# Eight PSUM banks dealt out anew in an attention loop: three for row maxima, three single ones for transposed scores

## The chip, the cores and the metric

The program runs on one core of a Trainium2 chip. The metric is the device time of one execution in microseconds, the median of three runs. One more execution was recorded by the hardware profiler; the rows shown in this document come from it.

## What is computed

One pre-norm transformer layer on x of shape (4, 512, 128), in float32: attention with 16 heads of 8 dimensions in which the values are the keys, then a mixture of experts (8 experts, 2 for each token, hidden width 512).

```python
n = layernorm(x)
q, k = n @ Wq + bq, n @ Wk + bk          # heads of 8 columns, v = k
x = x + softmax(q @ k.T * 128 ** -0.5) @ v
n = layernorm(x)
gate = softmax(n @ w_gate.T)             # the two largest per token: weights cw
x = x + sum(cw[e] * (gelu(n @ W1[e] + b1[e]) @ W2[e] + b2[e]) for e in top2)
```

## The kernel before

The kernel writes each engine's queue by hand: one function per engine (`pe`, `act`, `dve`, `pool`, `sp`), semaphores between them, and every engine does its instructions strictly in the order in which they are written. Nothing reorders them at run time.

The work goes batch by batch (b = 0 to 3). Attention of a batch has 16 slots: slot s = 4 g + c is a group g of 4 heads and a block c of 128 keys. After the last batch follows the expert stage (46 blocks of 128 token rows), in which TensorE's matmuls `up` and `down` follow one another.

Attention needs two kinds of score matmul, both with 512 output columns, the size of one PSUM bank:

- *Row maxima.* `score_max(b, m)` computes tile m = 4 h + t (head h, 128 queries, all 512 keys) into an SM bank, and VectorE's `row_max` reduces it to a negated maximum per query (L855), which goes into column 24 of `q_aug`. 64 tiles per batch, about four per slot; they run 16 tiles ahead of the slot that needs them. Two SM banks alternate, so tile m waits until the maximum of tile m-2 is taken (`sm_max`).
- *Transposed scores.* When the 16 tiles of a head group are done, `turn_qr` transposes the queries with their maxima into MISC, and ScalarE's `take_qr` copies them into `qT1` (L641). Then `score_pair` computes 128 keys by 512 queries for two heads into one half of ST (four banks, L1241), ScalarE's `weights` takes the exponential of the pair, 1,024 columns in one instruction (L753), and TensorE's `values` multiplies the four heads' exponentials with the values into AV (L1253), one slot later. `exp_done` counts pairs; pair n waits until pair n-2 is read.

PSUM's eight banks are SM (2), ST (4), AV (1) and MISC (1). MISC is a single bank that all small jobs share in a fixed order (`misc_order`): transposes of x and of the output, projections, turned keys and queries, router logits.

In a slot TensorE's order is:

```python
for bb, m in sm[0:1]: score_max(bb, m)
if s < 4 * G: score_pair(b, s, 0)
for bb, m in sm[1:2]: score_max(bb, m)
if s < 4 * G: score_pair(b, s, 1)
for bb, m in sm[2:3]: score_max(bb, m)
# the slot's MISC job, then values of the slot before,
# then turn_qr if a head group opens next, then sm[3:]
```

ScalarE's order in a slot is: the exponentials, copies out of MISC, then work that is placed in certain slots (the hi parts of the next batch's q, k and v, LayerNorm's `ln_apply`, in batch 0 the split of the expert weights `split_w1`), then in every fourth slot the copy of AV (`take_av`, L745). VectorE's order is: row maxima, between them router and LayerNorm work that `between` places, and the MISC jobs that fall to it.

Before the first slot, the first 16 row-maximum tiles of batch 0 are computed in pairs in ST (`first_score_max`, L1221, and `first_row_max`, L862).

Of the kernel before, what the change touches and what calls it, by code (L numbers as in the profile page):

```python
# [20 lines left out]
def preln_attention_moe(nc, x, wq, bq, wk, bk, w_gate, W1, b1, W2, b2, out):  # L21
# [23 lines left out]
    with ExitStack() as ctx:  # L45
# [112 lines left out]
        SM = [psum(f"SM{i}", [P, N], F32) for i in range(2)]  # L158
        ST = psum("ST", [P, 2, 2, N], F32)
# [3 lines left out]
        SM16 = [s[:, :].bitcast(F16) for s in SM]  # L163
        ST16 = [ST[:, 1, i, :].bitcast(F16) for i in range(2)]

        UP = [ST[:, 0, i, :] for i in range(2)]
        Y = [ST[:, 1, i, :] for i in range(2)]

# [70 lines left out]
        PAIRS = G * 4 * 2  # L239
# [93 lines left out]
        def _(sp):  # L333
# [12 lines left out]
            def spread_k(b, n):  # L346

                if b <= 1:
                    sp.wait_ge(s_kTm, b + 1)
                else:  # L350
                    sp.wait_ge(exp_done, PAIRS * (b - 1))
                    sp.wait_ge(sm_max, SM_N * (b - 1))
                if b == 0:
                    sp.wait_ge(kT_done, n + 1)
                else:
                    sp.wait_ge(misc_free, misc_no["k", b, n] + 1)
                gs = slice(2 * n, 2 * n + 2)
                for j in range(4):
                    sp.dma_start(kTm[32 * j:32 * j + 32, b % 2, gs, j, :], kT[32 * j:32 * j + 32, gs, :]).then_inc(km_in[n], 16)
# [79 lines left out]
        def _(pool):  # L439
# [144 lines left out]
        def _(act):  # L584
# [18 lines left out]
            def first_kT(n):  # L603

                act.wait_ge(kT_full, n + 1)
                act.activation(kT[:, 2 * n:2 * n + 2, :].rearrange("p g n -> p (g n)"), SM16[n],
                               ACT.Copy).then_inc(kT_done, 1)
# [139 lines left out]
            def weights(b, s, pr):  # L747

                n = PAIRS * b + 2 * s + pr
                act.wait_ge(st_full, n + 1)  # L750
                if n >= 4:
                    act.wait_ge(av_step, (n - 4) // 2 + 1)
                act.activation(probs[:, n % 4, :, :], ST[:, n % 2, :, :], ACT.Exp, scale=SCALE).then_inc(exp_done, 1)  # L753

            for b in range(B):
                todo = blocks_after(b)
                for s in slots(b):
                    if s < 4 * G:
                        weights(b, s, 0)
                        weights(b, s, 1)  # L760
# [38 lines left out]
        def _(dve):  # L799
# [25 lines left out]
            def first_add_bias(n):  # L825

                dve.wait_ge(qk_full, n + 1)
                dve.tensor_tensor(qkf[:, 2 * n:2 * n + 2, :], SM[n][:, :].rearrange("p (t c) -> p t c", t=2),
                                  bqk[:, :].unsqueeze(1).broadcast_to([P, 2, 2 * C]), ALU.add).then_inc(qk_done, 1)
# [17 lines left out]
            def first_qT(n):  # L847

                dve.wait_ge(qT_full, n + 1)
                dve.tensor_copy(qT0[:, 0, 2 * n:2 * n + 2, :].rearrange("p g n -> p (g n)"), ST16[n]).then_inc(qT_done, 1)  # L850

            def row_max(b, m):

                dve.wait_ge(sm_full, SM_N * b + m + 1)
                dve.tensor_reduce(q_aug[:, b % 2, m % 4, m // 4, 24:25], SM[m % 2][:, :], AX.X, ALU.max,  # L855
                                  negate=True).then_inc(sm_max, 1)

            def first_row_max(m):
# [3 lines left out]
                dve.tensor_reduce(q_aug[:, 0, t:t + 2, m // 4, 24], ST[:, m // 2 % 2, :, :], AX.X, ALU.max,  # L862
                                  negate=True).then_inc(sm_max, 2)

            def first_xT():

                dve.wait_ge(xT_full, 1)
                dve.tensor_copy(xT[:, :], SM[0][:, :]).then_inc(xT_done, 1)
# [293 lines left out]
        def _(pe):  # L1162
# [32 lines left out]
            def score_max(b, m):  # L1195
# [7 lines left out]
                if SM_N * b + m >= LEAD + 2:  # L1203
                    pe.wait_ge(sm_max, SM_N * b + m - 1)
                h = m // 4
                pe.matmul(SM[m % 2][:, :], qT0[:, b % 2, h // 4, P * (m % 4):P * (m % 4) + P], kTm[:, b % 2, h // 4, h % 4, :],  # L1206
                          start=True, stop=True).then_inc(sm_full, 1)

            def first_score_max(m):
# [5 lines left out]
                if m == 2:  # L1215
                    pe.wait_ge(qT_done, 2)
                if m >= 4:
                    pe.wait_ge(sm_max, m - 2)
                rows_h = slice(32 * (m // 4), 32 * (m // 4) + 32)
                for t in (m % 4, m % 4 + 1):  # L1220
                    pe.matmul(ST[:, m // 2 % 2, t % 2, :], qT0[rows_h, 0, 0, P * t:P * t + P], kT[rows_h, 0, :],  # L1221
# [22 lines left out]

            def values(u):
# [5 lines left out]
                pe.wait_ge(exp_done, 2 * u + 2)  # L1251
# [127 lines left out]
            for n in range(2):  # L1379
                turn_k(0, n, SM16[n]).then_inc(kT_full, 1)  # L1380
            for n in range(2):
                turn_q(0, n, ST16[n]).then_inc(qT_full, 1)
# [5 lines left out]
            for b in range(B):  # L1388
# [22 lines left out]
                if b == B - 1:  # L1411
                    pe.wait_ge(exp_done, PAIRS * B)
# [30 lines left out]
```

## Time and profile before

| | |
|---|---|
| median of 3 runs | 385.55 us (384.42 to 386.39) |
| profiled execution | 384.67 us, its span 382.9 us |
| TensorE, VectorE, ScalarE, GpSimd busy | 85%, 68%, 64%, 36% of the span |
| mean granted TensorE clock | 0.949 |
| attention slots | from about 29 to 274 us |
| expert stage | from 274 to about 362 us |

The span runs from the first to the last instruction. Busy shares are means over stages with different limits. A matmul's recorded duration contains its way through the array, so matmuls that follow one another overlap in the records, and TensorE's busy time is more than the work it could not have done faster.

### The profile page before, as it was taken

The page shows a single profiled execution, that of the slowest core. Times are in us where ns is not written, and L with a number is a line of the kernel's source. Part 1 is how long each engine was busy: PE and PEld are TensorE (multiplying, and loading weights), DVE is VectorE, ACT ScalarE, POOL GpSimd, SP SyncE. Part 2 cuts the span into 40 slices and gives each one's busy share as a digit, 9 for nine tenths or more (in the row PEclk, how much of TensorE's full clock was granted, in tenths as well). Part 3 has the DMA queues.
Part 4 walks back from the last instruction along what each step waited for, and adds up shares of the span by engine and source line. Part 5 has one row for each costly group of instructions (what it writes and reads, how often), then busy time and mean ns, then how long its engine had stood idle before and what let it go on. Part 6 is the DMA issues. An engine that isn't in the chain of part 4 may idle for free.

```text
span 382.9 us, 7406 instructions
## 1 busy us (share of the span) xinstructions
PE 325.4 (85%) x2476; PEld 169.1 (44%) x2476; DVE 260.8 (68%) x665; ACT 245.5 (64%) x340; POOL 138.8 (36%) x154
## 2 busy tenths in 40 slices
PE   5777889799988989998898989999989999999800
PEld 2502323222322423342333322323579999999800
DVE  5496789577778789786689988785347644448204
ACT  1406868989859886657886566868857656555400
POOL 4993203212015105402200711103621777775550
PEclk9657999999999999999999999999999999999955
DMA  4989201100010100000110151000143778788114
GB/s 126 335 215 202 50 0 30 27 2 0 0 30 0 41 18 30 28 1 2 27 29 0 51 174 56 2 0 16 48 150 124 240 250 257 237 258 298 63 46 159
DMA packets 32839, 34.67 MB, mean 91 GB/s; under 512 B 3098, under 2 KB 23618, under 8 KB 32804
## 3 DMA queue, kind: packets, MB, share of 16 engines
q1 hardware_dynamic: 30308, 29.06, 26.1%
q0 software_dynamic: 2496, 5.15, 4.1%
q8 instruction: 21, 0.34, 0.4%
q14 instruction: 14, 0.11, 0.1%
HBM read 10.69 MB, written 9.25 MB: 52 GB/s over the span
## 4 chain that ended last, share of the span: by engine, by line
PE 54%; DVE 24%; ACT 9%; issue 6%; DMA 3%; POOL 1%; SPq 0%; POOLq 0%; DVEq 0%; ACTq 0%
DVE q_aug L855 14%; PE AV L1253 11%; PE ST L1325 10%; PE SM L1206 9%; PE ST L1241 7%; ACT probs L753 3%; PE ST L1307 3%; PE ST L1308 2%; PE ST L1309 2%; DVE q_aug L862 2%; DMA bqk<-L_attn_bk 2%; ACT xn L635 2%; ACT qT L641 2%; DVE stats L809 2%; PE MISC L1261 2%
## 5 line engine op out<-in xcount | busy, mean ns | idle before, releaser
L855 DVE TENSOR_REDUCE q_aug<-SM 128x1 f16<-128x512 f32 x240 | 153.5, 688 | 45.2 <-PE SM L1206 44.2
L753 ACT ACTIVATE probs<-ST 128x1024 f32<-128x1024 f32 x128 | 125.7, 1024 | 39.2 <-PE ST L1241 38.9
L1206 PE MATMUL SM<-kTm,qT 128*128 128x512 f16 x240 | 84.0, 388 | 14.9 <-DVE q_aug L855 9.7
L1241 PE MATMUL ST<-qT,kTm 128*128 128x512 f16 x256 | 76.2, 383 | 5.0 <-ACT qT L641 4.9
L1253 PE MATMUL AV<-probs,v_aug 128*32 128x512 f32 x512 | 68.2, 605 | 2.1 <-ACT avs L745 2.0
L1206 PEld LDWEIGHTS SM<-kTm,qT 128*128 128x128 f16 x240 | 19.8, 97 | 95.8 <-DVE q_aug L855 86.0
L528 POOL DMA_INDIRECT xs<-x2s,pos x32 | 31.5, 986 | 83.8 <-DVE pos L968 75.3
L1007 DVE TENSOR_TENSOR w<-ST,wblk 128x512 f32<-128x512 f32 x46 | 31.7, 691 | 37.5 <-PE ST L1309 34.9
L538 POOL DMA_INDIRECT yt<-w,dest x46 | 44.7, 972 | 20.1 <-issue 12.8
L665 ACT ACTIVATE w<-w 128x512 f32<-128x512 f32 x46 | 29.0, 630 | 35.0 <-DVE w L1007 32.2
L1325 PE MATMUL ST<-w 128*128 x368 | 50.9, 282 | 0.0
L1325 PEld LDWEIGHTS ST<-w 128*128 128x128 f32 x368 | 44.7, 192 | 0.1
L1241 PEld LDWEIGHTS ST<-qT,kTm 128*128 128x128 f16 x256 | 23.9, 98 | 33.0 <-issue 9.8
L1307 PE MATMUL ST<-xgT,wblk 128*128 128x128 f16 x184 | 33.2, 219 | 0.9 <-issue 0.5
L1309 PE MATMUL ST<-xgT,wblk 128*128 128x128 f16 x184 | 33.2, 219 | 0.0
L1308 PE MATMUL ST<-xgT,wblk 128*128 128x128 f16 x184 | 33.2, 219 | 0.0
L641 ACT ACTIVATE qT<-MISC 128x512 f16<-128x512 f16 x16 | 9.6, 598 | 23.2 <-PE MISC L1228 23.2
L462 POOL TENSOR_TENSOR x<-xt,att 128x128 f32<-128x128 f32 x16 | 7.0, 457 | 40.2 <-DVE att L876 40.1
L1017 DVE SCALAR_TENSOR_TENSOR x<-probs,wgt,x 128x128 f32<-128x128 f32 x32 | 9.0, 345 | 15.8 <-DMA probs<-yt 15.8
L1307 PEld LDWEIGHTS ST<-xgT,wblk 128*128 128x128 f16 x184 | 18.1, 98 | 2.8 <-issue 2.7
L1308 PEld LDWEIGHTS ST<-xgT,wblk 128*128 128x128 f16 x184 | 18.0, 98 | 0.4
L1309 PEld LDWEIGHTS ST<-xgT,wblk 128*128 128x128 f16 x184 | 18.0, 98 | 0.0
(166 smaller groups left out, 367.3 us busy)
## 6 DMA issues: line engine op xcount, KB each, us to landing
wblk<-wpk SPq DMA_DIRECT2D x46, 258.0 KB, 2.6
xg<-xs SPq DMA_DIRECT2D x10, 260.0 KB
xs<-xg SPq DMA_DIRECT2D x4, 520.0 KB, 9.2
w<-L_ffn_W SPq DMA_DIRECT2D x1, 2048.0 KB, 11.6
kTm<-kT SPq DMA_DIRECT2D x32, 64.0 KB, 2.0
probs<-yt SPq DMA_DIRECT2D x4, 512.0 KB, 4.8
xt<-L_attn_x SPq DMA_DIRECT2D x4, 256.0 KB, 6.4
out<-x SPq DMA_DIRECT2D x4, 256.0 KB
```

The costliest lines, as they stand in the source:

```text
L528: pool.indirect_dma_start(out=xs[b // 2], out_offset=bass.IndirectOffsetOnAxis(ap=pos[:, b, r, t:t + 1], axis=0), in_=x2s[:, t, :], in_off ...
L538: pool.indirect_dma_start(out=yt[f], out_offset=bass.IndirectOffsetOnAxis(ap=dest[:, f, 4 * q + j:4 * q + j + 1], axis=0), in_=ysb[:, gq % ...
L753: act.activation(probs[:, n % 4, :, :], ST[:, n % 2, :, :], ACT.Exp, scale=SCALE).then_inc(exp_done, 1)
L855: dve.tensor_reduce(q_aug[:, b % 2, m % 4, m // 4, 24:25], SM[m % 2][:, :], AX.X, ALU.max, negate=True).then_inc(sm_max, 1)
L1007: dve.tensor_tensor(hb[:, v % 2, :].rearrange("p (c n) -> p c n", c=HC), UP[v % 2].rearrange("p (c n) -> p c n", c=HC), wblk[:, v % RW, 2 ...
L1206: pe.matmul(SM[m % 2][:, :], qT0[:, b % 2, h // 4, P * (m % 4):P * (m % 4) + P], kTm[:, b % 2, h // 4, h % 4, :], start=True, stop=True).t ...
L1241: mm = pe.matmul(ST[:, n % 2, k % 2, :], kTm[:, b % 2, g, k, P * c:P * c + P], qT1[:, g % 2, :], start=True, stop=True)
L1253: last = pe.matmul(AV[32 * j:32 * j + 32, :], v_aug[:, b % 2, c, 4 * g + j, :], probs[:, (2 * u + j // 2) % 4, j % 2, :], start=(c == 0), ...
L1307: pe.matmul(col, wb[:, P * c:P * c + P], xgT[:, gq % 2, j, 0, :], start=True, stop=False)
L1308: pe.matmul(col, wb[:, P * c:P * c + P], xgT[:, gq % 2, j, 1, :], start=False, stop=False)
L1309: last = pe.matmul(col, wb[:, F + P * c:F + P * c + P], xgT[:, gq % 2, j, 0, :], start=False, stop=True)
L1325: last = pe.matmul(dst, hf[:, v % HR, P * c:P * c + P], w2[:, bass.ds(expert[v], 1), P * c:P * c + P].rearrange("p a n -> p (a n)"), start ...
```

## The change

PSUM becomes one tensor of six banks SS beside AV and MISC. Banks 0 to 2 are ST, one head each; banks 3 to 5 are SM. Row-maximum tile m waits for the maximum of tile m-3. Each transposed score waits for the exponential three heads earlier, each exponential covers one head (512 columns), and `exp_done` counts heads. The first 16 tiles use the six banks as three pairs. Banks used under other names (UP, Y, K16, Q16) move with them. On GpSimd, column 24 of `q_aug` is cleared before it is used again by batches 2 and 3.

```diff
-        SM = [psum(f"SM{i}", [P, N], F32) for i in range(2)]
-        ST = psum("ST", [P, 2, 2, N], F32)
+        SS = psum("SS", [P, 6, N], F32)
+        ST = [SS[:, i, :] for i in range(3)]
+        SM = [SS[:, 3 + i, :] for i in range(3)]
...
-        SM16 = [s[:, :].bitcast(F16) for s in SM]
-        ST16 = [ST[:, 1, i, :].bitcast(F16) for i in range(2)]
-
-        UP = [ST[:, 0, i, :] for i in range(2)]
-        Y = [ST[:, 1, i, :] for i in range(2)]
+        K16 = [SS[:, 3 + i, :].bitcast(F16) for i in range(2)]
+        Q16 = [SS[:, i, :].bitcast(F16) for i in (2, 5)]
+
+        UP = ST[0:2]
+        Y = SM[0:2]
...
-        PAIRS = G * 4 * 2
+        HEADS = G * 4 * 4
...
-                    sp.wait_ge(exp_done, PAIRS * (b - 1))
+                    sp.wait_ge(exp_done, HEADS * (b - 1))
...
                 qb = q_aug[:, b % 2, :, :, :]
+                if b >= 2 and n == 1:
+                    pool.memset(qb[:, :, :, 24:25], 0.0)
...
-            def weights(b, s, pr):
-
-                n = PAIRS * b + 2 * s + pr
+            def weights(b, s, j):
+
+                n = HEADS * b + 4 * s + j
                 act.wait_ge(st_full, n + 1)
-                if n >= 4:
-                    act.wait_ge(av_step, (n - 4) // 2 + 1)
-                act.activation(probs[:, n % 4, :, :], ST[:, n % 2, :, :], ACT.Exp, scale=SCALE).then_inc(exp_done, 1)
+                if n >= 8:
+                    act.wait_ge(av_step, (n - 8) // 4 + 1)
+                act.activation(probs[:, n // 2 % 4, n % 2, :], ST[n % 3], ACT.Exp, scale=SCALE).then_inc(exp_done, 1)
...
-                dve.tensor_reduce(q_aug[:, b % 2, m % 4, m // 4, 24:25], SM[m % 2][:, :], AX.X, ALU.max,
+                dve.tensor_reduce(q_aug[:, b % 2, m % 4, m // 4, 24:25], SM[(SM_N * b + m) % 3], AX.X, ALU.max,
...
-                dve.tensor_reduce(q_aug[:, 0, t:t + 2, m // 4, 24], ST[:, m // 2 % 2, :, :], AX.X, ALU.max,
+                dve.tensor_reduce(q_aug[:, 0, t:t + 2, m // 4, 24], SS[:, m % 6:m % 6 + 2, :], AX.X, ALU.max,
...
-                if SM_N * b + m >= LEAD + 2:
-                    pe.wait_ge(sm_max, SM_N * b + m - 1)
+                pe.wait_ge(sm_max, SM_N * b + m - 2)
                 h = m // 4
-                pe.matmul(SM[m % 2][:, :], qT0[:, b % 2, h // 4, P * (m % 4):P * (m % 4) + P], kTm[:, b % 2, h // 4, h % 4, :],
+                pe.matmul(SM[(SM_N * b + m) % 3], qT0[:, b % 2, h // 4, P * (m % 4):P * (m % 4) + P], kTm[:, b % 2, h // 4, h % 4, :],
...
-                if m >= 4:
-                    pe.wait_ge(sm_max, m - 2)
+                if m >= 6:
+                    pe.wait_ge(sm_max, m - 4)
...
-                n = PAIRS * b + 2 * s + pr
-                if n >= 2:
-                    pe.wait_ge(exp_done, n - 1)
                 if c == 0:
                     pe.wait_ge(misc_free, misc_no["qr", b, g] + 1)
                 for k in (2 * pr, 2 * pr + 1):
-                    mm = pe.matmul(ST[:, n % 2, k % 2, :], kTm[:, b % 2, g, k, P * c:P * c + P], qT1[:, g % 2, :],
-                                   start=True, stop=True)
-                mm.then_inc(st_full, 1)
+                    n = HEADS * b + 4 * s + k
+                    if n >= 3:
+                        pe.wait_ge(exp_done, n - 2)
+                    pe.matmul(ST[n % 3], kTm[:, b % 2, g, k, P * c:P * c + P], qT1[:, g % 2, :],
+                              start=True, stop=True).then_inc(st_full, 1)
...
-                pe.wait_ge(exp_done, 2 * u + 2)
+                pe.wait_ge(exp_done, 4 * u + 4)
```

## Rows read from the trace of the kernel before

**Rows 1.** Windows of attention batches: busy time (instructions) per engine, granted clock, DMA share, GB/s

```profile
core 0: us, PE busy (x) PEld busy (x) DVE busy (x) ACT busy (x) POOL busy (x), PEclk, DMA share, GB/s
...
29.00:90.00 61.00, 52.63 (x303) 18.28 (x305) 46.05 (x96) 50.77 (x71) 15.72 (x17) 0.96 0.27 48
90.00:152.00 62.00, 56.07 (x347) 20.44 (x339) 49.91 (x129) 49.09 (x66) 13.13 (x15) 1.00 0.07 17
...
214.00:274.00 60.00, 55.02 (x340) 18.30 (x339) 44.22 (x122) 43.47 (x55) 16.61 (x21) 1.00 0.15 51
```

**Rows 2.** Chain of waits, one slot of batch 0: start us, us, what

```profile
84.11 0.34 PE SM L1206
...
84.47 0.70 DVE q_aug L855
...
85.22 0.39 PE SM L1206
85.61 0.43 PE ST L1241 x2
86.04 0.22 PE SM L1206
86.26 1.00 PE AV L1253 x8
```

**Rows 3.** Groups of instructions by line: busy us, mean ns | idle before, releaser

```profile
L1206 PE MATMUL SM<-kTm,qT 128*128 128x512 f16 x240 | 84.0, 388 | 14.9 <-DVE q_aug L855 9.7
...
L862 DVE TENSOR_REDUCE q_aug<-ST 128x2 f16<-128x1024 f32 x8 | 9.5, 1226 | 0.8 <-PE ST L1221 0.6
```

**Rows 4.** Timeline of ScalarE, slots 6 to 9 of batch 0: start us, us

```profile
59.96 1.15 ACT L601 ACTIVATE q_aug<-qkf 128x512 f16<-128x512 f32 x2
...
67.98 1.02 ACT L613 ACTIVATE kT<-MISC 128x1024 f16<-128x1024 f16 x1
68.88 1.64 ACT L635 ACTIVATE xn<-xt,shift,rstd 128x128 f32<-128x128 f32 x4
70.42 0.62 ACT L707 ACTIVATE w<-w 128x512 f32<-128x512 f32 x1
...
71.61 0.58 ACT L745 ACTIVATE avs<-AV 128x512 f32<-128x512 f32 x1
72.08 1.93 ACT L753 ACTIVATE probs<-ST 128x1024 f32<-128x1024 f32 x2
73.89 1.03 ACT L624 ACTIVATE qT<-MISC 128x1024 f16<-128x1024 f16 x1
```

**Rows 5.** Timelines of ScalarE and TensorE, first slot of a head group, batch 0

```profile
80.92 0.60 ACT L641 ACTIVATE qT<-MISC 128x512 f16<-128x512 f16 x1 [0.24 <-PE MISC L1228]
82.29 1.94 ACT L753 ACTIVATE probs<-ST 128x1024 f32<-128x1024 f32 x2 [0.77 <-PE ST L1241]
...
81.66 0.59 PE L1241 MATMUL ST<-qT,kTm 128*128 128x512 f16 x2 [0.35 <-ACT qT L641]
...
83.05 1.06 PE L1253 MATMUL AV<-probs,v_aug 128*32 128x512 f32 x8
```

**Rows 6.** Timeline, the last exponentials and the last values of attention

```profile
270.85 1.94 ACT L753 ACTIVATE probs<-ST 128x1024 f32<-128x1024 f32 x2 [0.46 <-PE ST L1241]
...
272.84 1.06 PE L1253 MATMUL AV<-probs,v_aug 128*32 128x512 f32 x8 [0.15 <-ACT probs L753]
```

**Rows 7.** Timeline of TensorE, two of the last slots of batch 3

```profile
265.40 1.04 PE L1241 MATMUL ST<-qT,kTm 128*128 128x512 f16 x4
...
267.80 1.04 PE L1241 MATMUL ST<-qT,kTm 128*128 128x512 f16 x4
```

**Rows 8.** Timeline of TensorE: its longest waits in attention

```profile
72.24 1.07 PE L1253 MATMUL AV<-probs,v_aug 128*32 128x512 f32 x8 [1.67 <-ACT avs L745]
...
124.40 0.39 PE L1206 MATMUL SM<-kTm,qT 128*128 128x512 f16 x1 [1.35 <-DVE q_aug L855]
...
207.88 0.39 PE L1206 MATMUL SM<-kTm,qT 128*128 128x512 f16 x1 [0.64 <-DVE q_aug L855]
...
222.29 0.39 PE L1206 MATMUL SM<-kTm,qT 128*128 128x512 f16 x1 [1.14 <-DVE q_aug L855]
```

More of the change, by code:

```diff
@@ L605, in first_kT @@
                 act.wait_ge(kT_full, n + 1)
-                act.activation(kT[:, 2 * n:2 * n + 2, :].rearrange("p g n -> p (g n)"), SM16[n],
+                act.activation(kT[:, 2 * n:2 * n + 2, :].rearrange("p g n -> p (g n)"), K16[n],
                                ACT.Copy).then_inc(kT_done, 1)
@@ L758, in _ @@
                     if s < 4 * G:
-                        weights(b, s, 0)
-                        weights(b, s, 1)
+                        for j in range(4):
+                            weights(b, s, j)
                     for job in misc_of_slot(b, s):
@@ L827, in first_add_bias @@
                 dve.wait_ge(qk_full, n + 1)
-                dve.tensor_tensor(qkf[:, 2 * n:2 * n + 2, :], SM[n][:, :].rearrange("p (t c) -> p t c", t=2),
+                dve.tensor_tensor(qkf[:, 2 * n:2 * n + 2, :], SM[n].rearrange("p (t c) -> p t c", t=2),
                                   bqk[:, :].unsqueeze(1).broadcast_to([P, 2, 2 * C]), ALU.add).then_inc(qk_done, 1)
@@ L849, in first_qT @@
                 dve.wait_ge(qT_full, n + 1)
-                dve.tensor_copy(qT0[:, 0, 2 * n:2 * n + 2, :].rearrange("p g n -> p (g n)"), ST16[n]).then_inc(qT_done, 1)
+                dve.tensor_copy(qT0[:, 0, 2 * n:2 * n + 2, :].rearrange("p g n -> p (g n)"), Q16[n]).then_inc(qT_done, 1)
             def row_max(b, m):
                 dve.wait_ge(sm_full, SM_N * b + m + 1)
-                dve.tensor_reduce(q_aug[:, b % 2, m % 4, m // 4, 24:25], SM[m % 2][:, :], AX.X, ALU.max,
+                dve.tensor_reduce(q_aug[:, b % 2, m % 4, m // 4, 24:25], SM[(SM_N * b + m) % 3], AX.X, ALU.max,
                                   negate=True).then_inc(sm_max, 1)
@@ L867, in first_xT @@
                 dve.wait_ge(xT_full, 1)
-                dve.tensor_copy(xT[:, :], SM[0][:, :]).then_inc(xT_done, 1)
+                dve.tensor_copy(xT[:, :], SM[0]).then_inc(xT_done, 1)
             def take_out(b, g):
@@ L1214, in first_score_max @@
                     pe.wait_ge(qT_done, 1)
-                if m == 2:
+                if m == 4:
+                    pe.wait_ge(kT_done, 2)
                     pe.wait_ge(qT_done, 2)
-                if m >= 4:
-                    pe.wait_ge(sm_max, m - 2)
+                if m >= 6:
+                    pe.wait_ge(sm_max, m - 4)
                 rows_h = slice(32 * (m // 4), 32 * (m // 4) + 32)
                 for t in (m % 4, m % 4 + 1):
-                    pe.matmul(ST[:, m // 2 % 2, t % 2, :], qT0[rows_h, 0, 0, P * t:P * t + P], kT[rows_h, 0, :],
+                    pe.matmul(SS[:, m % 6 + t - m % 4, :], qT0[rows_h, 0, 0, P * t:P * t + P], kT[rows_h, 0, :],
                               start=True, stop=True).then_inc(sm_full, 1)
@@ L1379, in _ @@
             for n in range(2):
-                turn_k(0, n, SM16[n]).then_inc(kT_full, 1)
+                turn_k(0, n, K16[n]).then_inc(kT_full, 1)
             for n in range(2):
-                turn_q(0, n, ST16[n]).then_inc(qT_full, 1)
+                turn_q(0, n, Q16[n]).then_inc(qT_full, 1)
             pe.wait_ge(s_rows, 32)
@@ L1411, in _ @@
                 if b == B - 1:
-                    pe.wait_ge(exp_done, PAIRS * B)
+                    pe.wait_ge(exp_done, HEADS * B)
                 for i in range(steps(b)):
```

## Prediction

> **What bounds the kernel now.** I first cut the span into stages [rows 1]. The four attention batches last from 29 to 274 us, and the change touches nothing outside them but the first 10 us of row maxima. In these stretches no engine is full. VectorE is busy 44 to 50 us of about 61, ScalarE 43 to 51; TensorE's figure of 53 to 56 counts the pipeline tail of single matmuls, so it is an upper bound. The granted clock is 1.00 there (0.96 in the first), the 2.4 GHz level, so the clock is not the matter. Something must therefore wait in a cycle, and the chain of waits shows it [rows 2]. One slot of the loop, without extra work, runs: score matmul of row-maximum tile D (0.34), its row maximum on VectorE (start 84.47, next matmul at 85.22), tile B (0.39), two transposed-score matmuls (0.43), tile C (0.22), the value matmuls (1.00). From 84.11 to 86.26 + 1.00 that is 3.15 us. I call the four row-maximum tiles of a slot D, A, B, C in the order in which they reach VectorE (D and A stand back to back after the value matmuls) and the four transposed scores k0 to k3. TensorE's own work is less: eight matmuls of 0.215 (half of the 0.43 for two) and 1.00 make 2.72, and about 0.1 more lies between C and the values: from k0 to the values it takes 83.05 - 81.66 = 1.39 where B does not wait [rows 5], and k0, k1, B, k2 and k3 are 1.075 of that, which leaves 0.315 for C and the gap. So about 0.3 us of each slot is the wait at B for a free SM bank, of which there are two. That is what the third SM bank attacks.
>
> **The change part by part: the row-maximum side.** B now waits for the row maximum three tiles back, which is C of the slot before. C was issued before the 1.00 us of values, so it is done long before. The whole wait of about 0.3 us at B goes. What is late next decides the rest.
>
> **The transposed-score side.** Four banks become three, one head each. Head n may be written when exponential n-3 is done. For k3 that is the exponential of k0 of the same slot. Before, k2 and k3 waited for an exponential of the slot before, a whole slot of slack. So a new cycle stands in every slot, and TensorE's queue is in order: behind k3 wait C, the transposes into MISC, the values, and then D and A, thus VectorE and, after them, k0.
> Its length: k0 to the start of its exponential. For a pair this is 82.29 - 81.66 = 0.63 [rows 5]; a single head is ready one matmul, 0.215, sooner: 0.415. The exponential of 512 columns does not stand in the trace. The nearest rows are ScalarE copies of 512 columns out of PSUM, 0.58 for AV and 0.60 for qT [rows 4, 5]. At 1,024 columns a copy takes 1.02 to 1.03 [rows 4] and an exponential 1.02 (one step of 0.9 less than 1.93 for two), so the function makes no difference. I take 0.59. From its end to the matmul: 0.05 where the values waited for an exponential (270.85 + 1.94 to 272.84) [rows 6], 0.14 where k0 waited for the copy of qT (80.92 + 0.60 to 81.66) [rows 5]. That k0 waits for two semaphores; k3 waits for one, like those values, so I take 0.05 and keep 0.14 for the upper end. Sum from k0 to k3: 0.415 + 0.59 + 0.05 = 1.055, where k0, k1, B and k2 fill only 0.86. A new wait of 0.195 in each slot.
>
> *Ordinary slots*: 0.44 (D, A) + 1.055 + 0.215 (k3) + 0.315 (C and the gap) + 1.00 = 3.02 against 3.15: a gain of 0.13. There are 39 of them: -5.1 us.
>
> *First slots of a head group*: there k0 waits for qT, VectorE catches up in that time, and B does not wait at all before: the 1.39 above. Now 1.055 + 0.215 + 0.315 = 1.58. A loss of 0.19, 13 times: +2.5.
>
> *Slots in which ScalarE has a burst of other work.* Before, the first exponential of a slot could be late by more than a microsecond before k0 of the next slot felt it. Now k3 feels it at once. ScalarE's exponentials take 4 steps per slot instead of 2. Two 1,024-column ones are followed after 1.81 (72.08 to 73.89), a 512-column copy after 0.47 (71.61 to 72.08) [rows 4]. I take 0.475 for one with two waits: four make 1.90, 0.09 more. With a burst e behind them, and counting from k0's exponential, the next slot's exponential can start after 1.90 + e, while TensorE would want it 2.165 + 0.855 = 3.02 later (0.855 is 0.44 + 0.415), or 2.93 plus the transposes (about 0.53) where there are some. So e above 1.12, or 1.555 with transposes, goes on the path. The bursts are sums of: a copy of kT or qT 0.9 (67.98 to 68.88), four LayerNorm pieces 1.54 (to 70.42), the W1 split 1.2 (to 71.61), the AV copy 0.47, two hi parts 1.15 less the overlap of 0.1 with what follows [rows 4]. By the slot lists of the program the slots that pay are: in batch 0 slots 7, 8, 9, 10, 13, 14 with 0.38, 1.05, 2.54, 0.53, 0.56, 0.08; in batches 1 and 2 slots 5, 6, 9 with 1.94 (e = 1.05 + 1.54 + 0.47 = 3.06), 0.48, 1.36, twice; slots 0 and 1 of batch 1 with 0.76; slot 5 of batch 3 with 0.9. Sum 14.4. At the heaviest places TensorE waits already before: 1.67 for the AV copy in slot 9 of batch 0 [rows 8], and by my estimate as much again in the other AV slots together: 3.4 in all. Net +11.0, bounded by 14.4 if none of it counts twice and by half, 5.5, if such waits fall together with those for VectorE.
>
> *Slots in which VectorE has extra work* (statistics, placing of tokens, the five-tile slots 1 to 3 of batch 0). The third bank lets TensorE pass one tile further before it waits: at most one row maximum, about 0.6. The large waits in batches 1 to 3 are 1.35, 0.64 and 1.14 [rows 8]. One of them can shrink by a row maximum plus the ordinary 0.3 at B: I take 0.9 each, and half as much in five slots with shorter ones: -5.0. The bounds are 1.8 (0.6 for the three alone) and 9.7, all that TensorE stood idle at these matmuls for VectorE [rows 3]. Slots 2 to 4 of batch 0 have a fifth tile, which before waits for the first of three to be read: three times 0.6 or so, of which a ScalarE burst takes a third back: -1.2.
>
> *Last slots of batch 3*, with no row maxima left: k0 to k3 stand back to back and a slot takes 267.80 - 265.40 = 2.40 [rows 7]. Now k3 comes 1.055 after k0 instead of 0.645: +0.41 in each of five slots, some tenths back at the end: +1.9.
>
> *First row maxima*: three pairs of banks in place of two. All that VectorE waits there for TensorE is 0.6 [rows 3]: -0.5.
>
> *Edits at nothing*: the two memsets on POOL stand before a subtraction that is used some slots later, and POOL is busy 13 of 62 us [rows 1]; if that cover were gone, turn_q and the qT copy behind it would be late by the memset. The counts of exp_done that SP waits for are doubled for the same moments, so the kTm DMAs behind them start as they did. Which banks serve UP, Y, K16 and Q16 moves no instruction. The expert stage shifts as a whole, since its TensorE work starts at the last exponentials.
>
> Sum: -5.1 + 2.5 + 11.0 - 5.0 - 1.2 + 1.9 - 0.5 = **+3.6 us** on the profiled execution's 384.67 (span 382.9 and 1.8 around it): 388.3. The median of the three runs, 385.55, is 0.9 above that execution, so I forecast 389.
>
> A page of the Trainium skill bears on the uncertain price. "ScalarE: Activation LUTs", section "What ACT_TABLE_LOAD costs", gives an ACTIVATE 186 ns and 0.833 ns per column, with an overlap of some 93 ns back to back: an estimate of 612 ns alone and 519 ns a step for 512 columns, 946 for 1,024. The trace's steps are shorter, 0.47 and 0.905. By the page the four exponentials cost 0.18 a slot more than the two, not 0.09, and with the 0.02 on each round trip the sum would come out about 2.2 us higher.
>
> **The rivals.** *Dearer round trip*: the hop from ScalarE to TensorE is 0.14 and the exponentials step by 0.53 (two hi parts of 512 columns take 1.15, one pass of the W1 split, the same size, 0.62 [rows 4]). Then 0.09 more in the 60 or so slots not set by ScalarE's sum, less where it is (+4), and 0.2 more in some 15 that are (+3): 389 + 7 = 396, or 395 with what overlaps. For it: the hop of 0.14 was measured at these very matmuls. Against it: two semaphores there.
> *Same*: TensorE's waits for ScalarE and VectorE fall together, so that a third of the 11.0 hides: 388.3 - 3.7 + 0.9, about 385.5.
> *Faster*: row maxima run ahead. All 9.7 us that TensorE stood idle for VectorE [rows 3] go instead of 5.0, and because VectorE's queue is then no longer behind in the burst slots, half of the bursts (5.5) is absorbed there: 3.6 - 4.7 - 5.5 = -6.6 on the median, so 379. It decides as soon as bursts and the new wait together cost less than about 11 us. In favour: VectorE is the busiest engine of batch 1. Against: k3's wait stands in the program and VectorE is not what it waits for. The rule in the Trainium skill, "Perfetto Trace Analysis", section "Matmuls", that independent matmul groups rotate through banks so that their evacuation overlaps the next matmuls, speaks for this rival; here one side gains a bank and the other loses one.
>
> **How the numbers follow.** Chances: forecast 0.55 (own range 386 to 393, the bounds being a third of the bursts hidden and half of the dearer hop), dearer round trip 0.15, same 0.15, faster 0.15. About 0.5% (1.9 us) is what a measurement can tell. Above 387.5 lie three quarters of the forecast and the dearer case, 0.57; within 383.6 and 387.5 the rest of the forecast and the same case, 0.28; below, 0.15. The range is 382 to 396: it leaves out most of the faster case and the top of the dearer one.
>
> **What would show it.** In the profile after: TensorE idle before the transposed scores, released by the exponentials, some 0.2 us in most slots and 1 to 2.5 us after bursts; the wait of the row-maximum matmuls for VectorE mostly gone; plain slots of 3.0; slots that open a head group 0.2 longer; exponentials near 590 ns each, 256 of them; last slots of 2.8. The prediction is wrong if k3 hardly waits (the exponential of 512 columns far below 0.5), or if ScalarE runs without a gap through whole batches.

## The result, and the profile after

The changed kernel takes 389.15 us (median, 387.49 to 391.12) against 385.35 for the kernel before beside it (four executions; 385.55 above is of three of them): 1.0108 times as long, 95% interval 1.0073 to 1.0143. The forecast was 389.0. A second measurement on another chip gave 1.012 (1.0051 to 1.0189). Ratios and their intervals are over undisturbed executions alone, while medians hold them all, so the two can differ by a few tenths of a per cent. The profiled execution took 389.04 us, span 387.3, against 384.67 and 382.9.

The groups of instructions by line answer to [rows 3]. First the transposed scores before, then three groups after:

```profile
L1241 PE MATMUL ST<-qT,kTm 128*128 128x512 f16 x256 | 76.2, 383 | 5.0 <-ACT qT L641 4.9
```

```profile
L756 ACT ACTIVATE probs<-SS 128x512 f32<-128x512 f32 x256 | 132.3, 606 | 32.1 <-PE SS L1244 31.3
L1244 PE MATMUL SS<-qT,kTm 128*128 128x512 f16 x256 | 87.0, 386 | 23.4 <-ACT probs L756 17.2
L1208 PE MATMUL SS<-kTm,qT 128*128 128x512 f16 x240 | 82.6, 385 | 2.4 <-DVE q_aug L858 2.3
```

TensorE's idle time before the row-maximum matmuls fell from 14.9 to 2.4 us. Before the transposed scores it rose from 5.0 to 23.4, of which 17.2 end with an exponential. The wait has changed sides, and it grew. The waits by place, after (us in total, times, longest):

```profile
PE SS L1244 <- ACT probs L756: 17.2, 19, 2.6
...
PE SS L1208 <- DVE q_aug L858: 2.3, 5, 1.4
```

Of the three long waits for VectorE in [rows 8], those at 124.40 and 207.88 are gone. The third, 1.14 us at 222.29, is not: after the change it is the longest of the five, 1.37 us.

```profile
224.74 0.39 PE L1208 MATMUL SS<-kTm,qT 128*128 128x512 f16 x1 [1.37 <-DVE q_aug L858]
```

The window of the second batch, after, beside [rows 1]: TensorE, VectorE and ScalarE are about as full as before, and the granted clock is the same.

```profile
90.00:152.00 62.00, 53.98 (x342) 19.90 (x340) 47.55 (x123) 49.77 (x96) 11.44 (x13) 1.00 0.06 15
```

One plain slot in the chain of waits, after (start us, us, what), beside [rows 2]:

```profile
91.13 0.54 PE SS L1208 x2
91.67 0.43 PE SS L1244 x2
92.10 0.22 PE SS L1208
92.32 0.21 PE SS L1244
92.53 0.04 issue
92.58 0.39 PE SS L1244
92.97 0.22 PE SS L1208
93.18 1.00 PE AV L1255 x8
```

VectorE has left the chain. B (92.10) follows k1 without a gap; the gap stands before k3 (92.58). In the timeline the same slot shows why:

```profile
91.51 0.59 PE L1244 MATMUL SS<-qT,kTm 128*128 128x512 f16 x2
91.92 2.06 ACT L756 ACTIVATE probs<-SS 128x512 f32<-128x512 f32 x4 [0.34 <-PE SS L1244]
...
92.57 0.10 PEld L1244 LDWEIGHTS SS<-qT,kTm 128*128 128x128 f16 x1 [0.53 <-ACT probs L756]
...
93.11 1.07 PE L1255 MATMUL AV<-probs,v_aug 128*32 128x512 f32 x8
```

k0 goes out at 91.51, its exponential starts 0.42 later and lasts 0.60, and k3 follows 0.05 after its end (92.58): 1.07, where 1.055 was forecast. The slot is 3.04 long, from the values at 90.07 to those at 93.11 (3.02 forecast, 3.14 before).

Other work that ScalarE does in one piece between exponentials is called a burst here, as in the prediction; the recorded expectations also call it a batch. One of them, timeline of slots 4 and 5 of batch 1, after:

```profile
115.23 1.17 ACT L604 ACTIVATE k_aug<-qkf 128x512 f16<-128x512 f32 x2
...
116.27 1.65 ACT L638 ACTIVATE xn<-x,shift,rstd 128x128 f32<-128x128 f32 x4
...
117.81 0.60 ACT L748 ACTIVATE avs<-AV 128x512 f32<-128x512 f32 x1
118.29 2.07 ACT L756 ACTIVATE probs<-SS 128x512 f32<-128x512 f32 x4
...
118.95 0.39 PE L1244 MATMUL SS<-qT,kTm 128*128 128x512 f16 x1 [1.99 <-ACT probs L756]
```

Three kinds of other work hold ScalarE from 115.23 to 118.29. k0, k1 and k2 lie ready in their banks, and TensorE stands at k3 for 1.99 us (1.94 forecast).

The last slots, TensorE's timeline, after, beside [rows 7]:

```profile
267.74 0.82 PE L1244 MATMUL SS<-qT,kTm 128*128 128x512 f16 x3
269.02 0.39 PE L1244 MATMUL SS<-qT,kTm 128*128 128x512 f16 x1 [0.46 <-ACT probs L756]
...
270.77 0.82 PE L1244 MATMUL SS<-qT,kTm 128*128 128x512 f16 x3
```

They take 3.03 and 2.84 where they took 2.40. The first matmul of the expert stage comes at 277.31 instead of 274.00: 3.3 us of the 4.4 between the two profiled executions arise in attention. The other 1.1 lies in the expert stage, whose length differs by as much between the profiled executions of this document (last section).

### The profile page after: what moved, and what is told of

Its sections match the earlier page's. It is cut to its first block, busy times and chain, and to the rows that moved or that the text cites. A ratio compares the mean times of both kernels' runs of the same rounds, so it can differ in the third digit from the quotient of the medians.

```text
span 387.3 us, 7661 instructions
## 1 busy us (share of the span) xinstructions
PE 325.4 (84%) x2476; PEld 169.3 (44%) x2476; DVE 259.9 (67%) x665; ACT 252.9 (65%) x468; POOL 139.2 (36%) x156
## 4 chain that ended last, share of the span: by engine, by line
PE 55%; ACT 17%; DVE 11%; issue 9%; DMA 4%; POOL 2%; SPq 1%; POOLq 0%; ACTq 0%; DVEq 0%
PE AV L1255 11%; PE SS L1244 11%; PE SS L1327 9%; PE SS L1208 8%; ACT probs L756 8%; DVE q_aug L858 4%; PE SS L1309 3%; ACT xn L638 2%; PE SS L1310 2%; PE SS L1311 2%; ACT qT L644 2%; DMA bqk<-L_attn_bk 2%; PE MISC L1263 2%; PE MISC L1231 1%; DMA xg<-xs 1%
## 5 line engine op out<-in xcount | busy, mean ns | idle before, releaser
L858 DVE TENSOR_REDUCE q_aug<-SS 128x1 f16<-128x512 f32 x240 | 153.4, 686 | 48.8 <-PE SS L1208 47.8
L756 ACT ACTIVATE probs<-SS 128x512 f32<-128x512 f32 x256 | 132.3, 606 | 32.1 <-PE SS L1244 31.3
L1244 PE MATMUL SS<-qT,kTm 128*128 128x512 f16 x256 | 87.0, 386 | 23.4 <-ACT probs L756 17.2
L1208 PE MATMUL SS<-kTm,qT 128*128 128x512 f16 x240 | 82.6, 385 | 2.4 <-DVE q_aug L858 2.3
L1244 PEld LDWEIGHTS SS<-qT,kTm 128*128 128x128 f16 x256 | 23.4, 97 | 81.4 <-ACT probs L756 52.2
L1010 DVE TENSOR_TENSOR w<-SS,wblk 128x512 f32<-128x512 f32 x46 | 31.7, 691 | 38.5 <-PE SS L1311 37.2
L1327 PE MATMUL SS<-w 128*128 x368 | 50.9, 282 | 0.0
L1327 PEld LDWEIGHTS SS<-w 128*128 128x128 f32 x368 | 44.7, 192 | 0.1
L1309 PE MATMUL SS<-xgT,wblk 128*128 128x128 f16 x184 | 33.2, 219 | 0.8 <-issue 0.5
L1311 PE MATMUL SS<-xgT,wblk 128*128 128x128 f16 x184 | 33.2, 219 | 0.0
L1310 PE MATMUL SS<-xgT,wblk 128*128 128x128 f16 x184 | 33.2, 219 | 0.0
L1309 PEld LDWEIGHTS SS<-xgT,wblk 128*128 128x128 f16 x184 | 18.0, 98 | 3.1 <-issue 2.9
L1310 PEld LDWEIGHTS SS<-xgT,wblk 128*128 128x128 f16 x184 | 18.0, 98 | 0.3
L1311 PEld LDWEIGHTS SS<-xgT,wblk 128*128 128x128 f16 x184 | 18.0, 98 | 0.0
```

The source lines that it names most:

```text
L756: act.activation(probs[:, n // 2 % 4, n % 2, :], ST[n % 3], ACT.Exp, scale=SCALE).then_inc(exp_done, 1)
L1010: dve.tensor_tensor(hb[:, v % 2, :].rearrange("p (c n) -> p c n", c=HC), UP[v % 2].rearrange("p (c n) -> p c n", c=HC), wblk[:, v % RW, 2 ...
L1208: pe.matmul(SM[(SM_N * b + m) % 3], qT0[:, b % 2, h // 4, P * (m % 4):P * (m % 4) + P], kTm[:, b % 2, h // 4, h % 4, :], start=True, stop= ...
L1244: pe.matmul(ST[n % 3], kTm[:, b % 2, g, k, P * c:P * c + P], qT1[:, g % 2, :], start=True, stop=True).then_inc(st_full, 1)
L1309: pe.matmul(col, wb[:, P * c:P * c + P], xgT[:, gq % 2, j, 0, :], start=True, stop=False)
L1310: pe.matmul(col, wb[:, P * c:P * c + P], xgT[:, gq % 2, j, 1, :], start=False, stop=False)
```

## The experiments

The lengths of slots below are the distances between the starts of the value matmuls in TensorE's timeline. I sorted 62 of the 63 (the last, behind the last scores, is left out) by what the slot holds; the eight put down to VectorE were picked with both traces at hand. The table gives the sum over each kind, less that of the kernel before, in us, in one profiled execution each. "Late bursts" and "both" are explained below, with their runs:

```
                          four singles  two max banks  changed  k3 behind C  late bursts  both
24 plain, 15 behind bursts    +0.1          +9.6        +6.1       +2.9         +4.2      +1.4
7 that open a head group      +0.7          +1.1        +1.7       +0.7         +1.7      +0.5
8 held by VectorE             +0.3          -1.9        -4.2       -5.0         -3.4      -3.9
3 with five tiles             +0.0          +0.8        +0.6       -0.4         -0.6      -0.9
5 last                        -0.2          +2.2        +2.2       +2.2         +2.0      +2.0
sum                           +1.0         +11.6        +6.4       +0.4         +3.9      -0.9
first values matmul           +1.0          -0.7        -2.6       -1.1         -2.5      -2.4
```

("k3 behind C" is the second run of that kernel. The first values matmul also moves with the start of the program: the changed kernel's second execution has -1.3 there and +7.3 in the slots. TensorE's granted clock fell inside single slots of some executions: four singles has a window of 0.57 from 127 to 131 us, in an opener that is 1.10 longer, and two max banks one of 0.66 from 72 to 77, as the changed kernel's second execution has from 71 to 76, where slot 9 of batch 0 is 0.85 and 0.79 longer than in the changed kernel's first. So differences of 1 us between columns mean little.)

### The two halves of the change apart

Four single-head banks and two for row maxima, so that only the exponentials are split:

```diff
-        ST = [SS[:, i, :] for i in range(3)]
-        SM = [SS[:, 3 + i, :] for i in range(3)]
+        ST = [SS[:, i, :] for i in range(4)]
+        SM = [SS[:, 4 + i, :] for i in range(2)]
...
-                pe.wait_ge(sm_max, SM_N * b + m - 2)
+                pe.wait_ge(sm_max, SM_N * b + m - 1)
...
-                    if n >= 3:
-                        pe.wait_ge(exp_done, n - 2)
+                    if n >= 4:
+                        pe.wait_ge(exp_done, n - 3)
```

> The split of the exponentials alone: four single-head banks, so that k3 waits for the slot before again, and two SM banks as before. My theory (the loss is the fourth head's wait for the first exponential of its own slot, plus bursts on ScalarE that it exposes): the loss goes and the gain at B goes too, so about the kernel before, 383 to 387 us, with 256 exponentials of about 606 ns. Rival theory (the loss is what 128 more instructions cost ScalarE): as slow as the changed kernel or slower, 389 or more.

Measured: 386.36 us, 1.0003 (0.9981 to 1.0026). This is as expected: 128 more instructions on ScalarE cost nothing that can be measured, and the rival falls.

Three single-head banks and two for row maxima (one bank unused):

```diff
-                pe.wait_ge(sm_max, SM_N * b + m - 2)
+                pe.wait_ge(sm_max, SM_N * b + m - 1)
...
-                pe.matmul(SM[(SM_N * b + m) % 3], ...
+                pe.matmul(SM[(SM_N * b + m) % 2], ...
```

> The transposed-score side alone: three single-head banks, but only two SM banks (one bank unused). My theory: the wait at B of 0.1 net per plain slot returns (39 slots, +4) and the longer VectorE waits return (+5 to 6), while the bursts stay: 397 to 401 us. Rival theory (the third SM bank buys nothing, VectorE is late anyway): 389.

Measured: 396.75 us, 1.0292 (1.0265 to 1.032), just under the expected range; the rival falls. So the parts are: the split 0, the loss of the fourth score bank 396.75 - 386.36 = +10.4, the gain of the third bank for row maxima 389.15 - 396.75 = -7.6. The runs behind the first two numbers share a chip; the third crosses two, and set against the kernel before on its own chip (1.0108 less 1.0292) the gain is 7.1. Plain slots are 3.14 long here as before: with two banks for row maxima the wait at B still covers the wait at k3.

### k3 later in TensorE's queue

The fourth transposed score behind tile C, so that C and its row maximum do not queue behind it:

```diff
...
                     if s < 4 * G:
-                        score_pair(b, s, 1)
+                        score_pair(b, s, (2,))
                     for bb, m in sm[2:3]:
                         score_max(bb, m)
+                    if s < 4 * G:
+                        score_pair(b, s, (3,))
```

> The changed kernel with k3 issued one matmul later, behind tile C. My theory: the 0.22 us that TensorE waits at k3 in a plain slot is filled with C, 0.2 us in about 55 slots, less where VectorE then becomes late: 378 to 382 us. Rival theory (ScalarE's total is the bound, the wait at k3 is only where it shows): within 1 us of the changed kernel, 389.

Measured: 388.33 us, 1.007 (1.0043 to 1.0096): the expectation missed, and the time is the one that the rival named, although plain slots fell to 2.83, which the rival does not explain. The same kernel a second time, on another chip:

> The fourth transposed score behind the third tile of row maxima, once more. Its profiled execution ended the attention 5.5 us earlier than the changed kernel and lost 1.7 us in the expert stage, where TensorE's clock stood at 0.50 for about 5 us. If the loss there comes and goes: 383 to 386 in this run, an attention end at 271 to 272 again. If it belongs to this order of work: 387 to 390, with the clock at 0.50 behind the attention again.

Measured: 383.96 us, 0.9941 (0.9901 to 0.9982). The attention is the same in both profiled executions (last value matmul at 271.2 and 272.2, slots longer than before by +0.3 and +0.4 in sum), and so is their time, 385.28 and 385.31 us. The two medians differ by executions of which there is no trace, and why is open. The first run's 388.33 against 389.15 is therefore no proof that the order is worth nothing; what it is worth is read from the slots. A plain slot of the second run, timeline:

```profile
90.17 1.07 PE L1255 MATMUL AV<-probs,v_aug 128*32 128x512 f32 x8
...
92.48 0.38 PE L1208 MATMUL SS<-kTm,qT 128*128 128x512 f16 x1
92.68 0.10 PEld L1244 LDWEIGHTS SS<-qT,kTm 128*128 128x128 f16 x1 [0.24 <-ACT probs L756]
92.69 0.38 PE L1244 MATMUL SS<-qT,kTm 128*128 128x512 f16 x1
93.00 1.06 PE L1255 MATMUL AV<-probs,v_aug 128*32 128x512 f32 x8
```

k3 is still 1.08 behind k0 (91.61), but C now fills the wait: 2.83 from values to values. The 15 slots behind bursts keep +8.0 of their +8.6, though; of the 6.0 us that the order gives back in the slots, 2.7 are in plain ones.

Further back still, behind the values:

```diff
                     if s >= 1 or b >= 1:
                         values(4 * G * b + s - 1)
+                    if s < 4 * G:
+                        score_pair(b, s, (3,))
```

> The changed kernel with k3 issued behind the values of the slot before, so that the first exponential of a slot has 1.2 to 2 us more to finish. My theory: besides the 0.2 us of each slot most of the 11 us for ScalarE's bursts goes, and the last slots of batch 3 lose their wait: 368 to 376 us. Rival theory (bursts are ScalarE's own sum and not a matter of slack): as with k3 behind C, about 380.

Measured: 390.67 us, 1.0111 (1.0086 to 1.0136). Both expectations missed. The page of this run, groups, and its waits (us in total, times, longest):

```profile
L756 ACT ACTIVATE probs<-SS 128x512 f32<-128x512 f32 x256 | 138.3, 603 | 47.8 <-PE SS L1244 46.9
```

```profile
PE SS L1244 <- ACT qT L644: 6.9, 15, 1.0
PE AV L1255 <- ACT avs L748: 5.3, 5, 2.6
PE SS L1244 <- ACT probs L756: 1.3, 5, 0.3
```

TensorE's wait for exponentials is gone (1.3), but now ScalarE starves (46.9 against 31.3): the exponential of k3 comes 1 us later, and behind it in ScalarE's queue the copies of AV and qT, for which TensorE then waits (5.3 and 6.9 us; in the changed kernel 4.3 for qT and no such wait for AV). The bank was not the only thing held by the order.

### How long may ScalarE be away

Six bursts of six copies of 512 columns, about 3.2 us each, in the same six slots of both kernels. The output of these copies is used by nobody.

```diff
+            LATE = ((1, 13), (2, 1), (2, 10), (2, 13), (3, 2), (3, 6))
+            def more_work(k):
+                act.wait_ge(s_wf[1], 16)
+                for i in range(6 * k, 6 * k + 6):
+                    if i >= 3:
+                        act.wait_ge(s_extra, i - 2)
+                    act.activation(extra[:, i % 3, :], w2[:, i % 6, :], ACT.Copy).then_inc(s_extra, 1)
...
+                    if (b, s) in LATE:
+                        more_work(LATE.index((b, s)))
```

> The changed kernel with six batches of extra work on ScalarE: in six slots that open no group and carry a light load, six copies of 512 columns (about 3.2 us together) behind the slot's exponentials. Nothing reads them, TensorE and VectorE do what they did. Theory (with three banks the fourth transposed score waits for the first exponential of its own slot, so ScalarE may be away for only about 1.1 us before TensorE stands): each batch costs what is over 1.1 to 1.6 us, 1.6 to 2.1 us each, some +10 us on the changed kernel: 397 to 402. Rival (the cover is no narrower than before; batches cost the same in both layouts): the same as the kernel before loses with the same batches, 389 to 392 in all. Second rival (ScalarE's total is the bound): all six batches count in full, about 408.

> The kernel before with the same six batches of six copies of 512 columns behind the exponentials of the same slots. Theory (the first pair of a slot is out of its banks a slot ahead of the scores that take them, so ScalarE may be away for some 2.5 us and more): +0 to +3 us, 385.5 to 389. Rival (the cover is the same in both layouts): the loss is the one of the changed kernel, about +10, 395 to 397.

Measured: the changed kernel with bursts 401.56 us, 1.0383 (1.0317 to 1.045), as expected; the kernel before with bursts 391.09 us, 1.0087 (1.0042 to 1.0132), a little over the expected +3 and far from the rival's +10. Set against 1.012 without them, the bursts cost the changed kernel 2.6%, some 10 us, and the kernel before 0.9%, some 3.4. The same burst (slot 2 of batch 3) in both timelines, first the changed kernel, then the kernel before:

```profile
239.05 3.24 ACT L768 ACTIVATE extra<-w 128x512 f16<-128x512 f32 x6
...
242.16 2.07 ACT L758 ACTIVATE probs<-SS 128x512 f32<-128x512 f32 x4
242.83 0.39 PE L1258 MATMUL SS<-qT,kTm 128*128 128x512 f16 x1 [1.62 <-ACT probs L758]
```

```profile
233.65 3.22 ACT L765 ACTIVATE extra<-w 128x512 f16<-128x512 f32 x6
...
235.68 0.60 PE L1255 MATMUL ST<-qT,kTm 128*128 128x512 f16 x2
...
236.42 1.07 PE L1267 MATMUL AV<-probs,v_aug 128*32 128x512 f32 x8
236.76 1.92 ACT L755 ACTIVATE probs<-ST 128x1024 f32<-128x1024 f32 x2
```

In the changed kernel TensorE stands at k3; the six slots behind the bursts are longer by 1.58, 1.15, 1.95, 1.46, 1.57 and 2.01, in all 9.7 us (10 expected). In the kernel before all four scores and the values pass while ScalarE is away. It loses time in another place, 2.3 us behind the third burst and 1.3 behind the last: a copy out of the one MISC bank queues behind the burst, and the next transposes into MISC wait for it. TensorE's timeline of the kernel before with bursts, third burst:

```profile
207.29 0.40 PE L1242 MATMUL MISC<-ident,q_aug 128*128 128x128 f16 x4 [2.11 <-ACT qT L626]
```

The granted clock was 0.59 from 208 to 212 us, behind this wait, so a part of the 2.3 is the clock's. That the scores' cover is narrower in the changed kernel is shown, and with it the largest term of the prediction.

### ScalarE's bursts behind the first exponential of the next slot

```diff
+                        weights(b, s, 0)
+                        flush()
+                        for j in range(1, 4):
+                            weights(b, s, j)
...
                     if b == 0 and s in W_SLOTS:
-                        split_w1(W_SLOTS.index(s))
+                        late.append(lambda e=W_SLOTS.index(s): split_w1(e))
```

and the same for the high parts, the layer normalisation of a later batch, the bias, the gate's exponential and the AV copy. In the changed kernel:

> The changed kernel with ScalarE's batches behind the first exponential of the next slot alone, the order on TensorE as the change has it. Theory (batches between the fourth and the first exponential are the loss of the three single banks): 11 us of bursts less what the remaining small copies keep, 379 to 384, so that the change would be a gain without them. Rival (the wait only moves to the values or to the next score): 387 to 390.

Measured: 386.97 us, 0.9996 (0.9958 to 1.0035). That is 1.1% less than the changed kernel's ratio, where 5 to 10 us (1.3 to 2.6%) were expected, and next to the rival's 387; in the slots it is 2.5 us. The timeline of slots 5 and 6 of batch 1:

```profile
116.79 0.39 PE L1257 MATMUL SS<-qT,kTm 128*128 128x512 f16 x1 [0.47 <-ACT probs L756]
...
121.27 0.39 PE L1257 MATMUL SS<-qT,kTm 128*128 128x512 f16 x1 [1.04 <-ACT probs L756]
```

k3 no longer waits 1.99 in slot 5, but 1.04 in slot 6. Slot by slot, those that paid for a large burst in the changed kernel are 1.1 to 1.5 shorter, and the ones behind them 0.4 to 2.0 longer. From one k3 to the next, ScalarE must do four exponentials (1.90) and whatever else is queued, in whichever order. Moving the burst spreads it over two slots, and that gave 2.5 us in all. My expectation counted the bursts as gone.

Together with k3 behind C:

> The changed kernel with two edits: the fourth transposed score behind the third tile of row maxima (as in the earlier run), and ScalarE's batches (splitting W1, the first layer normalisation, the high parts, the gate's exponential, the copy of the attention output) behind the first exponential of the next slot instead of behind the fourth of their own. The same instructions in all. Theory (what is left of the loss is batches that stand between the fourth exponential of a slot and the first of the next): most of some 8 us goes, 377 to 384, below both kernels. Rival (the slots are then held by VectorE's row maxima, 4 of 0.69 us and the work between them, and the batches only move the wait to the values): 385 to 390.

Measured: 381.75 us, 0.9888 (0.9826 to 0.995): the fastest version here, below both kernels, with the last values done at 270.2 instead of 273.9. The table says where from: plain slots and those behind bursts only 1.4 over the kernel before, VectorE's slots 3.9 below it.

Two controls, the late bursts with the old banks and with four single ones:

> The kernel before with ScalarE's batches behind the first exponential of the next slot, its banks and its order on TensorE untouched: the control for the two runs with late batches. Theory (two pairs of banks cover the batches anyway; 3.4 us of waits for ScalarE in all): -2 to 0 us against the kernel before. Rival (late batches are worth some 6 us in any layout, and the run that fell below both kernels owes it to them alone): -5 to -7 us.

> Four single-head banks and two for row maxima (the split of the exponentials alone) with the late batches: the same 384 to 387 as without them if the third bank for row maxima is what the late batches let the changed layout use; 379 to 382 if the third bank is worth nothing once they are late.

Measured: pairs 392.72 us, 1.0165 (1.0086 to 1.0243); four singles 388.58 us, 1.0039 (0.9994 to 1.0084). Both expectations for the pairs missed: late bursts cost there. The four singles lie 1.6 above the range expected without a gain, and far from the 379 to 382 of the other case. One reason for the pairs stands in the timeline, slot 5 of batch 0:

```profile
54.05 1.02 ACT L753 ACTIVATE probs<-ST 128x1024 f32<-128x1024 f32 x1 [2.67 <-PE ST L1254]
...
54.98 0.59 ACT L745 ACTIVATE avs<-AV 128x512 f32<-128x512 f32 x1
...
55.62 1.06 PE L1266 MATMUL AV<-probs,v_aug 128*32 128x512 f32 x8 [0.42 <-ACT avs L745]
```

Behind a pair's exponential of 1.02 the AV copy is late for the values; behind a single one, with its step of 0.475, it comes some 0.45 sooner, and the same slot loses nothing in the changed kernel with late bursts. With pairs that slot and two like it lose 0.5 each. The slots are 6.2 us longer in sum, and the rest is not taken apart. So late bursts do not help by themselves: neither of the two layouts with two banks for row maxima gained from them.

The changed kernel again, beside these two and the second run of k3 behind C:

> The changed kernel itself once more, on the chip of the other three: 1.1% over the kernel before, as in its own measurement (1.0073 to 1.0143).

Measured: 390.68 us, 1.012 (1.0051 to 1.0189), as expected.

## Why the prediction was right

It was right in the sum and in its two largest terms, the new wait and the bursts. Some smaller terms agree only because errors in them cancel, and the sum is closer than its parts deserve: the forecast had 3.6 us, all before the expert stage, and the profiled executions differ by 3.3 there and by 1.1 in the expert stage, which the forecast put at nothing. From the two profiled executions:

```
                                       forecast  measured
ordinary slots and ScalarE's bursts      +5.9      +6.1   (-5.1 + 11.0; 24 plain -2.5, 15 others +8.6)
first slots of a head group              +2.5      +1.7   (7; the others fall into other kinds)
VectorE's slots                          -5.0      -4.2   (8)
five-tile slots                          -1.2      -1.2   (slots 0 and 1: -1.7, slots 2 to 4: +0.6)
last slots of batch 3                    +1.9      +1.7   (+2.2, and 0.5 back at the end)
first row maxima                         -0.5      -0.5
start of the program                               -0.3
sum                                      +3.6      +3.3
```

The first row maxima run from 17.64 to 28.07, before from 17.96 to 28.88; the difference of the two starts is the last term.

**The new wait.** k0 to k3 is 1.07 against 1.055, a plain slot 3.04 against 3.02, six undisturbed openers +0.13 to +0.24 against +0.19. The hop to k3 is 0.05, so the dearer round trip falls, and the four exponentials are followed after 1.90, as forecast. The Trainium skill, "ScalarE: Activation LUTs", section "What ACT_TABLE_LOAD costs", has figures that give an estimate of 612 ns for one of 512 columns alone and 519 a step: the first agrees with the 606 of the group, the second does not with the 475 that the measurement gives, and the measurement decides.

**ScalarE's bursts.** The waits at k3 are, in batch 0, 0.45, 1.14, 2.59, 0.59 and 0.61 (forecast 0.38, 1.05, 2.54, 0.53, 0.56), and 1.99, 0.55, 1.42 in batch 1 (1.94, 0.48, 1.36). One item was wrong: slot 9 of batch 2 was charged with 1.36 for a layer normalisation that the program does only in batches 0 and 1; the slot became 0.17 shorter. And one burst is not in the list. In slot 2 of batch 0, after the change, k3 waits 1.70, almost as long as in the slots charged with 1.94, because a layer normalisation and a W1 split hold ScalarE until 39.64:

```profile
36.91 1.65 ACT L638 ACTIVATE xn<-xt,shift,rstd 128x128 f32<-128x128 f32 x4 [1.32 <-POOL shift L457]
...
40.28 0.39 PE L1244 MATMUL SS<-qT,kTm 128*128 128x512 f16 x1 [1.70 <-ACT probs L756]
```

That slot is 2.3 longer than before, and it is why slots 2 to 4 came out at +0.6 where -1.2 was forecast. Slots 0 and 1, which the forecast did not price, came out 1.7 shorter. That the row of the five-tile slots agrees is luck.

**VectorE's slots.** The sum is near the forecast, but not by its items. The slot of the third long wait, which opens batch 3 and stands in the table among the openers, was to gain 0.9 and lost 0.65; with it the VectorE row is -3.5 against -5.0. The 0.65 is one short instruction of VectorE, first before, then after:

```profile
220.18 0.62 DVE L980 TENSOR_SCALAR exp_s<-exp_s 128x23 f32<-128x23 f32 x1
```

```profile
221.98 1.27 DVE L983 TENSOR_SCALAR exp_s<-exp_s 128x23 f32<-128x23 f32 x1
222.33 1.28 POOL L463 TENSOR_TENSOR x<-xt,att 128x128 f32<-128x128 f32 x3
```

Three GpSimd operations on x run beside it (last section); they started 0.29 before it then and 0.35 after it now. No term of the forecast held that. Less these 0.64 us the slot is as long as before, so the third bank gave back there about what an opener loses (some 0.2), not 0.9.

**The third bank.** It was worth 7.1 to 7.6 us by the run with two, and here the forecast's gains (5.1 + 5.0 + 1.2 + 0.5 = 11.8) are not the same quantity: with two banks k3's wait hides under B's (plain slots stay at 3.14 there), so a part of each bank's price shows only together with the other. The rotation of banks that the Trainium skill, "Perfetto Trace Analysis", section "Matmuls", recommends does pay on the side that gained a bank; the same runs price the bank taken from the other side at 10.4.

**The rivals.** *Same* assumed that a third of the bursts hides; it did not: the 15 slots behind them are 8.6 longer, where the forecast's own terms for them (11.0 less 15 times 0.13) make 9.0. *Faster* was to decide once bursts and the new wait cost less than some 11 us together. The runs with two banks for row maxima put them at 10.4, and still it did not come, since the gain on the other side is 7.1 to 7.6. The 9.7 us of [rows 3] did go for the most part (2.3 are left), but the bursts were not absorbed with them, so its point of decision was set too high.

## What to carry to other kernels

When banks move from one side of a loop to the other, price both sides by what the reader of a bank is away for: a burst on ScalarE costs what exceeds the work that TensorE can do before it meets a bank that is not yet read. Count the longest such absence, not the mean load. An instruction that must wait belongs behind those that need not, but only as far back as the next engine's queue allows: here one place further gave back 6.0 us in the slots, and a place behind the values took 5.9 of them away again.

## What the runs showed of the hardware

**The clock.** Shortly after attention TensorE waits 0.9 to 1.2 us for a layer normalisation. In some executions its granted clock then falls to the lower level. Windows over that place, first k3 behind C (first run), then the changed kernel:

```profile
274.00:278.00 4.00, 3.19 (x45) 2.79 (x41) 3.66 (x16) 2.82 (x5) 1.67 (x3) 1.00 0.61 186
278.00:282.00 4.00, 3.45 (x21) 2.80 (x22) 0.04 (x1) 2.98 (x7) 0.94 (x1) 0.77 0.40 149
282.00:286.00 4.00, 4.00 (x24) 3.96 (x22) 1.71 (x13) 0.83 (x2) 0.22 (x1) 0.50 0.18 63
```

```profile
280.00:284.00 4.00, 2.73 (x37) 2.42 (x34) 3.42 (x16) 2.84 (x5) 1.24 (x2) 1.00 0.64 200
284.00:288.00 4.00, 3.56 (x31) 2.81 (x31) 0.40 (x1) 2.51 (x6) 1.16 (x1) 1.00 0.36 135
```

The third number from the end is the granted clock: 0.50 is 1.2 GHz, 1.00 is 2.4. They had stood for 1.13 and 1.16 us after the same matmuls; one fell and the other did not. In seven of the fourteen profiled executions expert matmuls of 128 columns, which last 216 to 230 ns otherwise, reach 314 ns. The wait is 1.01 to 1.17 us in these seven and 0.94 to 1.18 in the other seven, so its length does not tell them apart. The seven took 110.9 to 114.2 us from the last value matmul to the end of the span, the other seven 109.6 to 111.2. That is as large as the gains argued over here, and it may be what separates the two results of k3 behind C: the clock fell in both profiled executions, the other executions have no trace, so this stays open.

**The hop.** k0 followed the copy of qT after 0.14 us before [rows 5] and after 0.05 in the changed kernel (94.54 + 0.60 to 95.19). Its two waits stand in the other order now: the bank first before, the copy first after. No run varied this order by itself, so the order as the cause is argued, not shown.

**VectorE beside GpSimd.** VectorE's instruction on 23 columns above takes between 0.26 and 1.27 us in the fourteen profiled executions: 0.62 in the kernel before, 1.27 in both executions of the changed one. In every one it ends 0.03 to 0.05 us behind the end of the second of the three GpSimd operations on x that run beside it. No run moved those operations by themselves, so that they hold it is argued, not shown.
